# Two-pass block-sparse attention with a routed expert layer: the second score pass of one unit run beside the first pass of the next

### What does this kernel compute?

```python
xn = layernorm(x)                                  # x: 16 batches x 512 tokens x 256
q, k, v = heads(xn @ Wq.T), heads(xn @ Wk.T), heads(xn @ Wv.T)   # 16 heads of 16
q, k = rope(q), rope(k)
k1 = k.reshape(b, H, 16, 32 * 16) @ k_lod1.T       # one key for each block of 32 tokens
scores1 = einsum(q, k1)                            # the 8 best of the blocks are attended to
attend = (one of the best blocks, or within 128 tokens) & causal
attn = softmax(where(attend, q @ k.T * SCALE, -inf))
y_attn = (attn @ v) @ Wo.T
# feed-forward on the same xn: 6 of 32 experts for each token, and a shared expert
routed = sum over the chosen experts of c * (silu(xn @ g.T) * (xn @ u.T)) @ down.T
shared = (silu(xn @ sg.T) * (xn @ su.T)) @ sd.T
return x + y_attn + routed + shared
```

### What was edited?

Three things change inside the attention function. First, a stage now holds the second pass of unit u and the first pass of unit u + 1, item by item, with two score banks for each pass instead of four shared; the preparation of unit u + 2 (rotation, choice of blocks, stack loads) is hung between the items. A half has 17 stages, of which the first has only a first pass and the last only a second one; the loops over the batches are written out. Second, keys and queries come into the stacks in two loads of four heads each, the first as soon as the second pass has left those heads. Third, in half 1 the expert rows of the half's own batches are summed into the residual tile `part`, which then goes straight to the output; four tiles of rows are summed in each stage. The constants are also loaded in another order, and `xT` and `spart` are doubled.

```diff
-        summed = [(TB * g + q, None) for g in range(1) for q in range(TB)]
-        for g in range(1, BH):
-            summed += [(TB * g + q, None) for q in range(TB)] + [(TB * (BH + g - 1) + q, g - 1) for q in range(TB)]
-        summed += [(TB * (B - 1) + q, BH - 1) for q in range(TB)]
+        summed = []
+        for g in range(BH):
+            summed += [(TB * g + q, False) for q in range(TB)] + [(TB * (BH + g) + q, True) for q in range(TB)]
...
+            def keys_in(u, g):
+                b, c = divmod(u, 2)
+                if u >= 2:
+                    for j in range(2):
+                        sp.wait_ge(s_sF[2 + j], FILLS * (u - 2) + (FILLS // 2) * (g + 1))
                 for r in range(4):
-                    sp.dma_start(kst[c][HD * r:HD * r + HD].bitcast(F32), ks_d[bass.ds(b, 1), c, r // 2].rearrange("o h d t -> d (o h) t")).then_inc(s_st[c], 16)
+                    sp.dma_start(kst[c][HD * r:HD * r + HD, 4 * g:4 * g + 4, :].bitcast(F32),
+                                 ks_d[b, c, r // 2, 4 * g:4 * g + 4].rearrange("h d t -> d h t")).then_inc(s_st[c][g], 16)
...
+            def stage(u):
+                b, c = divmod(u, 2)
+                if u >= 0:
+                    maxima_in(u, 1)
...
+                if u + 2 < units:
+                    keys_in(u + 2, 0)
+                    queries_in(u + 2, 0)
+                    selection_out(u + 2)
+                if u + 1 < units:
+                    maxima_in(u + 1, 0)
+                if u + 2 < units:
+                    selection_in(u + 2, 0)
+                    keys_in(u + 2, 1)
+                    queries_in(u + 2, 1)
+                    selection_in(u + 2, 1)
...
             def gather(n):
-                t, j = summed[n]
-                r, u = n % RG, n // RG
+                t, own = summed[n]
+                r, u, o = n % RG, n // RG, old[n]
                 if u > 0:
-                    pool.wait_ge(s_ob[r], 16 * u)
+                    pool.wait_ge(s_ad, n - RG + 1)
...
-                if j is not None:
-                    pool.wait_ge(s_ps, 16 * j + 16)
-                pool.dma_start(total[:, r, :], part_t[t]).then_inc(s_tl[r], 16)
+                if not own:
+                    if o >= 2:
+                        pool.wait_ge(s_ob[o % 2], 16 * (o // 2))
+                    pool.dma_start(total[:, o % 2, :], part_t[t]).then_inc(s_tl[o % 2], 16)
...
+            def stage(u):
+                b, c = divmod(u, 2)
+                exps, maxs, prep = u >= 0, u + 1 < units, u + 2 < units
+                even = exps and c == 0
+                for i in range(NI):
+                    if maxs:
+                        score_max(u + 1, i)
+                    if exps:
+                        score_exp(u, i)
+                    if i == 1 and exps:
+                        max_rows(u, 1)
+                    if i == 3 and even:
                         values(b)
...
+                    if i == 7 and prep:
+                        block_scores(u + 2)
+                    if i == 11 and exps:
+                        times_v(u, 0)
+                    if i == 12 and prep:
+                        selection(u + 2)
+                    if i == 13:
+                        if maxs:
+                            max_rows(u + 1, 0)
+                        if even:
+                            gates(b, 0)
...
+                if exps:
+                    times_v(u, 1)
...
+            def maxima(u, i):
+                (tiles, heads), j = IT1[i], i % 2
+                dve.wait_ge(s_sR[j], FILLS * u + i // 2 + 1)
...
-            def add_rows():
+            def add_rows(b):
...
+                t, own = summed[n]
+                r, u, o = n % RG, n // RG, old[n]
+                if own:
+                    target = part[:, t % TB, :]
+                    dve.wait_ge(s_xr, 16 * b + 16)
+                else:
+                    target = total[:, o % 2, :]
+                    dve.wait_ge(s_tl[o % 2], 16 * (o // 2) + 16)
                 dve.wait_ge(s_gt[r], 16 * TOPK * (u + 1))
                 for k in range(TOPK):
-                    ins = nc.vector.scalar_tensor_tensor(total[:, r, :], yk[:, r, k, :], K.weights[:, t, k:k + 1], total[:, r, :],
-                                                         ALU.mult, ALU.add)
+                    ins = nc.vector.scalar_tensor_tensor(target, yk[:, r, k, :], K.weights[:, t, k:k + 1], target, ALU.mult, ALU.add)
...
+            def stage(u):
...
+                for i in range(NI):
+                    if maxs:
+                        maxima(u + 1, i)
+                    if i == 1 and exps:
+                        max_rows(u, 1)
+                    if i < 6 and prep:
+                        rotate_part(u + 2, i)
+                    if i == 6 and prep:
+                        block_keys(*divmod(u + 2, 2))
+                    if i in (7, 9) and even and b > 0:
+                        output(b - 1, (i - 7) // 2)
+                    if 8 <= i < 12 and prep:
+                        selection_part(u + 2, i - 8)
+                    if i == 14 and maxs:
+                        max_rows(u + 1, 0)
+                    if i in (15, 16) and even:
+                        shared(b, 0, i - 15)
+                    if i == 17 and exps:
+                        rows_out(u, 0)
+                    if i == 19 and even:
+                        for piece in range(2):
+                            shared(b, 1, piece)
+                    if i in ADDS and exps and half == 1:
+                        add_rows(b)
+                if exps:
+                    rows_out(u, 1)
```

More of the change, by code:

```diff
@@ L715, with __init__, bank @@
 CAND = NB - 1 + 8
-NCONST = 14
+NCONST = 8
+NLATER = 5
 SB = 4
+ADDS = (4, 12, 13, 18)
 class Bank:
[L723 to L726, removed]
+    def __init__(self, order, banks):
+        self.order = order
+        self.at = {x: (i % banks, i // banks + 1) for i, x in enumerate(order)}
+    def bank(self, name, b):
+        return self.at[name, b][0]
     def count(self, name, b):
-        return self.uses[self.bank[name]] * b + self.nth[name] + 1
+        return self.at[name, b][1]
 def attention(nc, x, xn_d, xs_d, part_d, y_d, out, ks_all, A, K, half):
@@ L818, in attention @@
         s_wd = sem("split_stored")
-        s_st = [sem(f"stack{c}_loaded") for c in range(2)]
+        s_st = [[sem(f"stack{c}_loaded{g}") for g in range(2)] for c in range(2)]
         s_zr = sem("stack_rows_cleared")
         s_zd = sem("zero_rows_stored")
+        s_kz = sem("key_rows_spread")
         s_kb = sem("k1_spread")
@@ L826, in attention @@
         s_sw = sem("selT_stored")
-        s_sl = [sem(f"selT{c}_loaded") for c in range(2)]
+        s_sl = [[sem(f"selT{c}_loaded{g}") for g in range(2)] for c in range(2)]
         s_dg = sem("diag_ready")
@@ L867, in attention @@
         out_t = out.rearrange("b (t p) n -> (b t) p n", p=P)
-        summed = [(TB * g + q, None) for g in range(1) for q in range(TB)]
-        for g in range(1, BH):
-            summed += [(TB * g + q, None) for q in range(TB)] + [(TB * (BH + g - 1) + q, g - 1) for q in range(TB)]
-        summed += [(TB * (B - 1) + q, BH - 1) for q in range(TB)]
+        summed = []
+        for g in range(BH):
+            summed += [(TB * g + q, False) for q in range(TB)] + [(TB * (BH + g) + q, True) for q in range(TB)]
+        old = [sum(1 for k in range(n) if not summed[k][1]) for n in range(NT + 1)]
+        res_v = part_v if half == 0 else out[b0:b0 + BH].rearrange("b (t p) n -> b p t n", p=P)
         block = ctx.enter_context(nc.Block())
@@ L881, in _ @@
         def _(sp):
[L882 to L888, removed]
+            by_k = lambda src: src.rearrange("(k p) n -> p k n", p=P)
@@ new lines, in _ @@
+            sp.dma_start(identf[:], A.ident).then_inc(s_c, 16)
+            tokens_in(0)
+            sp.dma_start(oT[64:82, :], A.krows).then_inc(s_kr, 16)
+            for dst, src in loads:
+                sp.dma_start(dst, src).then_inc(s_c, 16)
+            for g in range(2):
+                keys_in(0, g)
+            for dst, src in later:
+                sp.dma_start(dst[:], by_k(src)).then_inc(s_c2, 16)
+            sp.wait_ge(s_zr, 1)
+            sp.dma_start(zrow_d, qst[0][80:82].bitcast(F32)).then_inc(s_zd, 16)
@@ L970, in _ @@
+            tokens_in(1)
+            split_out(0)
+            sp.wait_ge(s_zd, 16)
+            for g in range(2):
+                queries_in(0, g)
+            selection_out(0)
+            for g in range(2):
+                selection_in(0, g)
+            sp.wait_ge(s_zr, 2)
+            for u in range(-1, units):
+                stage(u)
             part_out(BH - 1)
@@ L1026, in store @@
             def store(n):
-                pool.wait_ge(s_ad, n + 1)
-                pool.dma_start(out_t[summed[n][0]], total[:, n % RG, :]).then_inc(s_ob[n % RG], 16)
+                t, own = summed[n]
+                if not own:
+                    pool.wait_ge(s_ad, n + 1)
```

(195 more changed lines are left out.)

533 lines of the change are left out of this document (186 added, 347 removed).

### What did one profiled run look like?

The page is one execution under the profiler, slowest core; times in us unless marked ns, Lnnn a source line. Parts: engine busy times, 40 slices in busy tenths (PEclk is TensorE's granted clock), DMA queues, the critical chain, the costliest instruction groups (busy, mean ns, idle before and its releaser), DMA issues. The chain is left out here.

```text
span 3115.3 us, 52004 instructions
## 1 busy us (share of the span) xinstructions
PE 2355.8 (76%) x15937; PEld 1776.5 (57%) x15938; DVE 1760.7 (57%) x5929; ACT 968.1 (31%) x2190; POOL 1157.7 (37%) x1448
## 2 busy tenths in 40 slices
PE   2677617787877887849999999946878778778781
PEld 1445504555555655528999999934545545545551
DVE  5666655655555556514553333337676776676772
ACT  1111104343343433412333333313334334334330
POOL 0000056666666400004443333332155454454463
PEclk9677658889889988979999999977989889888886
DMA  4122257656666653345555555556557656656632
GB/s 138 61 82 81 88 137 177 180 148 164 179 152 165 145 75 55 59 172 184 169 171 169 169 171 169 171 141 122 103 123 151 133 127 144 134 128 143 125 113 64
DMA packets 281375, 419.41 MB, mean 135 GB/s; under 512 B 38586, under 2 KB 198211, under 8 KB 280428
## 3 DMA queue, kind: packets, MB, share of 16 engines
q1 hardware_dynamic: 177358, 222.98, 31.7%
q0 software_dynamic: 46896, 128.00, 14.3%
q10 hardware_dynamic: 57010, 67.19, 6.1%
HBM read 242.59 MB, written 176.62 MB: 135 GB/s over the span
## 5 line engine op out<-in xcount | busy, mean ns | idle before, releaser
L648 POOL COPY wtile<-w_gate_up 128x512 f32 x416 | 256.2, 645 | 728.1 <-PE psG L616 385.5
L1517 DVE TENSOR_REDUCE m_h<-psS_h 128x1 f32<-128x512 f32 (+2 forms) x768 | 351.5, 503 | 262.0 <-PE psS_h L1133 261.0
L1152 PE MATMUL psS_h<-qst_h,kst_h 128*128 128x512 f32 (+3 forms) x1024 | 396.7, 446 | 107.0 <-DMA qst_h<-mT_h 95.4
L1128 PE MATMUL psS_h<-kst_h,qst_h 128*128 128x512 f32 (+3 forms) x1024 | 397.8, 437 | 79.0 <-DVE m_h L1517 64.7
L989 POOL DMA_INDIRECT xs_d<-xns_h,idx_h x384 | 380.7, 991 | 206.3 <-issue 112.2
L1023 POOL DMA_INDIRECT yk_h<-y_d,gidx_h x384 | 381.4, 993 | 122.5 <-issue 122.5
L616 PE MATMUL psG<-xT,wtile 128*128 128x128 f32 x3328 | 407.5, 276 | 0.0
L616 PEld LDWEIGHTS psG<-xT,wtile 128*128 128x128 f32 x3328 | 389.7, 193 | 0.5 <-DVE xT L684 0.4
L1330 ACT ACTIVATE p0T_h<-psS_h 128x512 f32<-128x512 f32 x256 | 145.4, 600 | 699.6 <-PE psS_h L1157 696.5
L1152 PEld LDWEIGHTS psS_h<-qst_h,kst_h 128*128 128x128 f32 x1024 | 219.7, 218 | 126.0 <-DMA qst_h<-mT_h 66.6
L1128 PEld LDWEIGHTS psS_h<-kst_h,qst_h 128*128 128x128 f32 x1024 | 208.4, 205 | 110.2 <-DVE m_h L1517 61.3
(11 more groups left out here) (177 smaller groups left out, 3976.7 us busy)
## 6 DMA issues: line engine op xcount, KB each, us to landing
xrow<-xs_d SPq DMA_DIRECT2D x208, 256.0 KB, 2.6
y_d<-yrow ACTq DMA_DIRECT2D x208, 256.0 KB, 2.1
kst_h<-k_split SPq DMA_DIRECT2D x128, 256.0 KB
qst_h<-q_split SPq DMA_DIRECT2D x128, 256.0 KB
k_split<-ksp SPq DMA_DIRECT2D x64, 256.0 KB, 2.6
q_split<-split_h SPq DMA_DIRECT2D x64, 256.0 KB, 2.3
xin<-in_x SPq DMA_DIRECT2D x16, 512.0 KB, 6.2
xn_d<-xnorm SPq DMA_DIRECT2D x16, 512.0 KB, 4.1
```

Source lines behind the costliest of these rows:

```text
L648: nc.gpsimd.tensor_copy(wtile[:, j, i], w_all[:, :, bass.ds(cols["v"][2 * j + i], 2 * I)]).then_inc(s_wt[i], 1)
L1128: nc.tensor.matmul(psS[:, j, at:at + n], qst[c][:, h, P * t:P * t + P], kst[c][:, h, 0:n], start=True, stop=False)
L1152: nc.tensor.matmul(psS[:, j, at:at + n], kst[c][:, h, P * t:P * t + P], qst[c][:, h, P * t:S], start=True, stop=False)
L1517: ins = nc.vector.tensor_reduce(m[:, heads[0], t:t + 1], psS[:, j, at:at + n], AX.X, ALU.max)
```

### What were the times without the change?

| what | value |
|---|---|
| time, median of 3 runs | 3117.84 us (3105.41 to 3121.31) |
| profiled execution, its own time | 3116.99 us |
| its span | 3115.3 us |
| mean granted clock of TensorE | 0.865 |
| PE busy | 2355.8 us (76%) |
| DVE busy | 1760.7 us (57%) |
| ACT busy | 968.1 us (31%) |
| POOL busy | 1157.7 us (37%) |

### Faster or slower?

| | before | after |
|---|---|---|
| time, median | 3116.93 us (3105.41 to 3121.31, 4 runs) | 2883.22 us (2867.07 to 2893.51, 4 runs) |
| span of the profiled execution | 3115.3 us | 2891.9 us |

The account below looks back on a forecast made before the run. It took the chain between a unit's passes, no full engine, as the bound. Savings of 120 us (half 0), 83 (half 1) and about 43 (end) sum to 246, less a little for DMA traffic: 2880 us, range 2780 to 3000.

Parts of the forecast that it names:

- The total and the direction: Whole kernel: 2880 us, range 2780 to 3000 us; faster 0.90, same 0.03, slower 0.07.
- heavier DMA traffic: Whole kernel: a little taken off the 246 us saving, as the DMA share is already 0.62 to 0.64.
- The wait between the passes: Attention: TensorE stands still 3.48 us while row maxima go through VectorE and a DMA; other work fills every such wait.
- The length of a unit: Attention before: about 50 us, from neighbouring second passes 51.5 us apart; TensorE's share some 39 us, VectorE's 36 in half 1.
- The length of a stage: Attention after: 42 us in half 0, saving 120 us; 45 us in half 1, saving 83 us.
- its way to a slower time: Attention, two banks per pass: VectorE's lumps hold up TensorE at every item, stages 54 us, end near 3180 us; slower 0.07.
- GpSimd's 43 us for four tiles: Half 1 stages: GpSimd takes about 10.8 us for each tile of rows, 43 us for a stage's four.
- The end: After the last store: the last four tiles' gathers and sums move inside the stages, about 43 us goes.
- a steadier clock: TensorE in attention: its share of some 39 us per unit would be less; no size given.

### Why the total was right, and which steps of it were not

**What made the kernel faster.** The main cause is that the two passes run side by side. Of the 223 us by which the profiled span fell, 123 lie between the first and last score matmuls of the two attention halves, where TensorE's idle time fell by 83.5 us (347.9 to 264.4) and its busy time for the same matmuls by 39 us at a higher granted clock (0.90 and 0.88 before, 0.93 and 0.90 after). With the passes of a stage put one after the other again, over four shared score banks, 99 of the 123 us came back, and the kernel took 3005.6 us in place of 2883.2. The other 24 us belong to the rest of the rework. Another 66 us come from the starts of the halves, the time from the last matmul of the stage before to the first score matmul; with the old order of loads and waits put back, 56 of them came back, and the kernel took 2931.7 us. The last 41 us come from the end, where four tiles of expert rows no longer follow the attention; this is read from the two traces alone.

**The total and the direction.** Forecast were 2880 us, and 2883.22 were measured. That they lie so close is partly luck, of errors that cancel: the stages were forecast to save 203 us and saved 123, and the starts, 66 us, were not in the sum at all. A few us were taken off for heavier DMA traffic. No run isolates that term; the DMA share of the two score stretches went only from 0.55 and 0.60 to 0.58 and 0.60, and with five of the six sums of expert rows left out half 1 was at its fastest with a share of 0.67.

**The wait between the passes.** The forecast said that TensorE would have other work while the row maxima go through VectorE and a DMA. The trace agrees: this wait was 95.4 us in 34 pieces before and does not appear after. But that it was what bounded a unit went too far. When the passes were put in turn again, most of the wait for the DMA did not return (20.7 us, and 23.4 us with each unit finished before the next first pass), and the time was lost all the same, at waits of TensorE for VectorE: at the choice of blocks alone 126.0 us within the score stretches, where the changed kernel has 90.5. A reading that fits, though no run shows it by itself: side-by-side passes give VectorE time to get its work done while TensorE has two streams to draw on, and the one DMA was only where the lag showed in the kernel before. How much each other part of the rework gives (loads by four heads, preparation a unit ahead, loops written out) stays open: with the passes in turn half 0 was 42 us faster than before, half 1 was 18 us slower, and these parts were not tried one by one.

**The length of a unit: the first step that failed.** The forecast took a unit as about 50 us, from two neighbouring second passes 51.5 us apart at the end of the trace. That was the last batch, which prepares no next one. By their first matmuls in the kernel before, second passes lie 54.1 to 60.9 us apart, and only the last two of each half are closer, 43.5 and 50.9 us. Over a whole half a unit took 858.8 / 16 = 53.7 us and 906.8 / 16 = 56.7 us. So the halves before, taken as about 800 and 808 us, and the halves after, forecast at 680 and 725 us and measured at 777.3 and 865.6, were all put too short, and the savings, which are differences, suffered less than the lengths. From the short unit followed too small a share for TensorE (39 us; after the change it is busy 42.0 us per unit in half 0 and 44.2 in half 1) and for VectorE in half 1 (36 us; it is busy 658.49 / 16 = 41.2).

**The length of a stage: the second.** Forecast were full stages of 42 and 45 us. Measured from the first matmul of a second pass to the last of a first pass, fifteen stages each, they took (1213.4 - 495.4) / 15 = 47.9 us and (2836.2 - 2028.0) / 15 = 53.9 us on average. The average hides two kinds: in half 0 most stages with the value, gate and output products of a batch took about 57 us and the ones between them about 41 us, in half 1 about 61 and 49. The two short stages at the ends of a half, forecast at 25 us each, took 37.7 and 21.6 us in half 0 and 35.8 and 21.6 us in half 1. VectorE's lumps, long runs of work that it does in one go, hold TensorE up. The forecast named them only as its way to a slower time, with stages of 54 us, and half 1 came to that length. The kernel was faster all the same, as a unit of half 1 had taken 56.7 us before and not 50, and half 0 stayed below 54 us. In half 0 the lump is the choice of blocks, about 3 us of wait in each stage (45.9 us there, 44.6 us in half 1). In half 1 the sums of expert rows come on top, six additions in a lump of 3 us with only two score banks behind it: with five of the six additions left out, half 1 fell from 865.6 to 782.2 us, level with half 0 (776.0), and the kernel to 2802.8 us. So GpSimd's 43 us for four tiles, the other bound named, did not set the stage.

**The wait could not just be stepped around.** With the block choice taken up two items later its wait went, but the same idle time came back in shorter pieces at the score banks, and TensorE's clock fell (from 0.93 and 0.90 to 0.91 and 0.85): 2931.9 us, 49 us slower.

**The end.** Forecast were 43 us, and 41.0 came. The step holds.

**The clock.** After a wait of 3.18 us in the changed kernel, which ended at 813.27 us, the granted clock is 0.50, that is 1.2 of the 2.4 GHz, from 814 to 817 us in slices of 1 us, and full again from 818 us on. The Trainium skill (TensorE: Matmul & The Clock Gate, section HAM oscillation — how this bites in real kernels) says of a kernel whose bursts of matmuls were parted by waits for a DMA that each burst started throttled. Here the wait was for VectorE, and the clock was 0.84 in the slice from 813 to 814 us: within a microsecond this trace agrees. The forecast had counted on a steadier clock and gave it no term of its own; in the two score stretches, where the clock rose from 0.90 and 0.88 to 0.93 and 0.90, TensorE was busy 39 us less.

### What carries over to other kernels?

Read the length of a loop turn from a turn in the middle, or from the first to the last use of a tile divided by the turns, never from the last turn, which prepares nothing. When two streams are woven to fill one engine's waits, add up the longest lumps of each engine that works in order and compare them with the depth of the buffers: with two banks for each pass, a 3 us lump on VectorE was a wait on TensorE here (more banks were not tried). And list the starts and the end of each stage as terms of their own: here they gave 107 of 223 us.

### What was not expected of the hardware?

The same idle time in more pieces came with more busy time. The kernel with the later block choice was idle for 266.6 us in its score stretches, the changed kernel for 264.4 us; yet TensorE was busy for 1433.9 us in place of 1378.5 us on the same matmuls, at a granted clock of 0.91 and 0.85 in place of 0.93 and 0.90. At the place looked at in each trace, the clock stayed at 0.50 for longer around two waits of 1.77 and 1.06 us (from 827 to 833 us, in slices of 1 us) than after a single one of 3.18 us (from 814 to 817 us). Whether it is the number of the waits or where they fall that costs the clock, no run tells apart.
